# Causal attention: sums of the exponents by VectorE, values copied out of PSUM by ScalarE

## What was changed

The exponents no longer accumulate their sums. VectorE sums all eight heads of a tile with one reduction, placed ahead of the reciprocal, which waits for it (`o.after`). The copy of the values out of PSUM moves from VectorE to ScalarE, where it comes first in each slot, ahead of the exponents.

```diff
@@ scalar
                 for h in range(CHEADS):
                     ins = nc.scalar.activation(pr[:, i % 2, h, :], L[:, i % 2, h, :], ACT.Exp,
-                                               bias=top[:, i % 2, h:h + 1], accum_out=total[:, i % 2, h:h + 1])
+                                               bias=top[:, i % 2, h:h + 1])
                 ins.then_inc(s["exp"], 1)
 
-            slots(exponentials=(exponentials, 1), transposed=(transposed, 2))
+            def values(i):
+                act.wait_ge(s["vps"], i + 1)
+                if i >= 2:
+                    act.wait_ge(s["out"], i - 1)
+                nc.scalar.activation(vals[:, i % 2, :, :].rearrange("p a t -> p (a t)"),
+                                     psO[:, :, :].rearrange("p a t -> p (a t)"), ACT.Copy).then_inc(s["vals"], 1)
+
+            slots(values=(values, 3), exponentials=(exponentials, 1), transposed=(transposed, 2))
@@ vector
-            def values(i):
-                dve.wait_ge(s["vps"], i + 1)
-                if i >= 2:
-                    dve.wait_ge(s["out"], i - 1)
-                v.tensor_copy(vals[:, i % 2, :, :], psO[:, :, :]).then_inc(s["vals"], 1)
-
...
                 dve.wait_ge(s["exp"], i + 1)
                 if i >= 2:
                     dve.wait_ge(s["norm"], i - 1)
+                o.after(v.tensor_reduce(total[:, i % 2, :], pr[:, i % 2, :, :], AX, ALU.add))
                 v.reciprocal(inv[:, i % 2, :], total[:, i % 2, :]).then_inc(s["inv"], 1)
 
-            slots(values=(values, 3), mask_scores=(mask_scores, 0), add=(add, 3), invert=(invert, 1))
+            slots(mask_scores=(mask_scores, 0), add=(add, 3), invert=(invert, 1))
```

## What the kernel has to compute

```python
def _L3_attn_ref(x, W_q, W_k, W_v, W_o):
    Q = jnp.einsum('hjk,blj->bhlk', W_q, x)
    K = jnp.einsum('hjk,blj->bhlk', W_k, x)
    V = jnp.einsum('hjk,blj->bhlk', W_v, x)
    mask = jnp.triu(jnp.ones((S, S), dtype=bool), k=1)
    scores = jnp.einsum('bhik,bhjk->bhij', Q, K)
    scores = jnp.where(mask, -jnp.inf, scores)
    weights = jax.nn.softmax(scores / math.sqrt(d_key), axis=-1)
    weights = jnp.where(mask, 0.0, weights)
    values = jnp.einsum('bhij,bhjv->bhiv', weights, V)
    return jnp.einsum('hvk,bhlv->blk', W_o, values)
...
h = h + _L3_attn_ref(_layernorm(h, axis=-1), L3_attn_W_q, L3_attn_W_k, L3_attn_W_v, L3_attn_W_o)
```

## The kernel as it stood

| what | value |
|---|---|
| time, median of 3 | 2239.03 us (2238.84 to 2240.89) |
| the profiled execution: time, span | 2237.5 us, 2235.9 us |
| busy over the span: PE, DVE, ACT, POOL | 91%, 62%, 50%, 18% |
| the loop over tiles, first score matmul to last add | 1048.37 to 1098.45 us |
| 1073 to 1078 us, busy of 5.00: PE, DVE, ACT, POOL | 4.36, 3.45, 4.75, 2.44 us |
| mask starts of tiles 5 and 7 | 1074.34 and 1083.60 us (9.26 for two tiles) |
| eight exponents of one tile, with the reads of their sums | 1067.50 to 1070.67 us (3.17) |
| two ScalarE activations of 128x128 with a factor for each partition and no accumulated sum (L471), back to back; one alone | 0.68 us; 0.385 us |
| ScalarE copy of the transposed weights, 128x1024 (L1131) | 1.02 us |
| ScalarE copy of 128x512 out of PSUM (L1125) | 0.60 us |
| VectorE copy of the values, 128x512 (L1162) | 0.69 us |
| the 16 value matmuls of one tile at full clock (L1238) | 1.09 us |
| granted TensorE clock in 1058 to 1062, 1063 to 1068, 1068 to 1073 us | 0.50, 0.66, 1.00 |

### One profiled run, no edit

The page is one execution under the profiler, slowest core; times in us unless marked ns, Lnnn a source line. Parts: engine busy times, 40 slices in busy tenths (PEclk is TensorE's granted clock), DMA queues, the critical chain, the costliest instruction groups (busy, mean ns, idle before and its releaser), DMA issues. The chain is left out here.

```text
span 2235.9 us, 49595 instructions
## 1 busy us (share of the span) xinstructions
PE 2029.4 (91%) x21168; PEld 1395.7 (62%) x21168; DVE 1387.8 (62%) x2276; ACT 1121.8 (50%) x2032; POOL 407.2 (18%) x328
## 2 busy tenths in 40 slices
PE   6758858999799999875889999999999999999997
PEld 1122426878654444543767777777777777777776
DVE  6869764444346666365566676576676666666665
ACT  0046122232246666313556666666666666666664
POOL 0000042212100000002322122122222212222211
PEclk9989888999989999987999999999999999999998
DMA  9900022221050000001200010100101010010000
GB/s 387 423 11 0 23 72 78 78 78 41 3 165 0 0 0 0 17 10 46 121 1 4 21 39 23 39 24 1 39 24 38 23 39 1 23 39 1 1 1 10
DMA packets 24808, 108.70 MB, mean 49 GB/s; under 512 B 2729, under 2 KB 12105, under 8 KB 16825
## 3 DMA queue, kind: packets, MB, share of 16 engines
q1 hardware_dynamic: 24642, 106.25, 13.2%
HBM read 88.90 MB, written 0.56 MB: 40 GB/s over the span
## 5 line engine op out<-in xcount | busy, mean ns | idle before, releaser
L2762 PE MATMUL gh_psH<-gh_w,gh_zT 128*128 128x256 f32 x2048 | 488.7, 384 | 0.7 <-DVE g_hacc L2706 0.7
L2762 PEld LDWEIGHTS gh_psH<-gh_w,gh_zT 128*128 128x128 f32 x2048 | 376.7, 190 | 82.3 <-issue 38.4
L2561 POOL TENSOR_TENSOR gh_p<-gh_p,gh_tot 128x800 f32<-128x800 f32 x128 | 192.4, 1524 | 814.7 <-DVE gh_tot L2690 814.7
L2599 ACT ACTIVATE gh_sq<-gh_zT 128x2048 f32<-128x2048 f32 x64 | 237.5, 3710 | 2.5 <-DVE gh_dred L2641 2.5
L2731 PE MATMUL gh_psR<-g_xT,gh_qkv 128*128 128x256 f32 x960 | 225.7, 388 | 0.0
L2731 PEld LDWEIGHTS gh_psR<-g_xT,gh_qkv 128*128 128x128 f32 x960 | 170.2, 190 | 48.5 <-ACT gh_qT L2579 13.5
L2630 ACT ACTIVATE gh_pT<-gh_psR 100x512 f32<-100x512 f32 x256 | 139.1, 594 | 97.0 <-PE gh_psR L2771 97.0
L2579 ACT ACTIVATE gh_qT<-gh_psR 128x512 f32<-128x512 f32 x240 | 143.6, 598 | 75.9 <-PE gh_psR L2731 75.9
L2620 ACT ACTIVATE gh_zT<-gh_psS 128x512 f32<-128x512 f32 x128 | 72.7, 594 | 181.4 <-PE gh_psS L2835 181.4
L2688 DVE TENSOR_REDUCE gh_tot<-gh_p 128x16 f32<-128x1600 f32 x64 | 116.4, 1818 | 72.0 <-ACT gh_p L2613 72.0
L2677 DVE TENSOR_REDUCE gh_top<-gh_psS 128x16 f32<-128x1600 f32 x64 | 116.8, 1825 | 67.9 <-PE gh_psS L2793 66.9
(11 more groups left out here) (492 smaller groups left out, 3346.2 us busy)
## 6 DMA issues: line engine op xcount, KB each, us to landing
gene_ring<-in_genes SPq DMA_DIRECT2D x39, 1120.0 KB, 11.9
gh_w<-in_g_w SPq DMA_DIRECT2D x8, 2048.0 KB
delta_y_rolled<-delta_y SPq DMA_DIRECT2D x32, 448.0 KB
gh_qkv<-in_g_qkv SPq DMA_DIRECT2D x8, 1224.5 KB, 5.5
lstm_maskB<-lstm_mask_rows SPq DMA_DIRECT2D x4, 1024.0 KB, 13.8
lstm_w<-in_lstm SPq DMA_DIRECT2D x1, 2560.0 KB
lstm_w<-in_lstm SPq DMA_DIRECT2D x1, 2048.0 KB, 7.4
delta_w<-in_delta SPq DMA_DIRECT2D x1, 1408.0 KB, 7.1
```

The costliest lines, as they stand in the source:

```text
L2561: nc.gpsimd.tensor_tensor(PR[:, spans, :, :], PR[:, spans, :, :], tot[:, spans, :].unsqueeze(3).broadcast_to([P, SPANS // 2, 4, LATENT]), ...
L2599: a(SQ[:, :, :].rearrange("p n h -> p h n"), zT[:, t.v % 2, :, :, :].rearrange("p h r t -> p h (r t)"), ACT.Square).then_inc(s["sq"], 1)
L2762: ins = mm(psH[:, 0:FF2], zT[:, t.v % 2, h, :, :].rearrange("p r t -> p (r t)"), W1[:, t.out_group % 2, h, :], start=h == 0, stop=h == GHE ...
```

## Forecast, written ahead of the run

A loop of waits through output projection, add, reciprocal, GpSimd and transposes sets the pace: six turns +6.8 us, first sums +0.55, last copy 0.09 shorter, together +7.3 us. Predicted 2246.3 us, range 2243.3 to 2250.3.

## Measured

New time over old: 1.0054, so slower.

| | before | after |
|---|---|---|
| time, median | 2239.96 us (2238.84 to 2241.41, 4 runs) | 2253.22 us (2251.27 to 2255.31, 4 runs) |
| ratio to before | | 1.0054, 95% interval 1.0042 to 1.0067 |
| span of the profiled execution | 2235.9 us | 2249.7 us |
| start to the first mask of the loop | 1049.64 us | 1048.39 us |
| first mask to the end of the last add | 48.81 us | 59.64 us |

The kernel is slower by 13.3 us between the medians, 12.1 us by the ratio. The forecast was 7.3 us, with an upper end of 2250.3 us. Of the difference between the two traces 10.8 us lie in the loop over tiles, 4.2 us behind it, and -1.25 us ahead of it, where both kernels have the same code.

A forecast was written before the change was run, and what follows sets the result against it.

The forecast's parts named there:

- the length of a turn: In the loop over token tiles, one turn of the waits grows from 4.46 by 1.25 to 5.71 us; six turns +6.8 us.
- The small term for the start of the loop: The first tile's sums come about 0.55 us later: 1.25 of reduction, less 0.7 of faster exponents.
- ScalarE follows: ScalarE's own loop per tile, with the copy of the values added, takes some 5.2 us, so it keeps up with 5.71.
- The copy leaving VectorE saved nothing: The copy of the values (0.69 us) leaves VectorE, but stood where VectorE waited for TensorE anyway.
- the clock, taken as a symmetric 2 or 3 us: A step of TensorE's clock at another moment can move the kernel's time by 2 or 3 us either way.
- the stages behind simply start later: Stages after the tile loop are only shifted by its +7.3 us; no added time of their own was forecast.

## Afterwards

### Why the loop was forecast right and the size wrong

**Main cause.** The kernel became slower because the reduction of the sums, 1.21 us over 128x1024, stands in a closed chain: output projection, add to the stream, (now reduction,) reciprocal, GpSimd's multiplication, transposes, next output projection. No engine is full in it (of 4 us of the kernel after, 1084 to 1088, TensorE was busy for 2.82, ScalarE for 2.81 and VectorE for 2.53), so each microsecond in the chain is a microsecond for each tile. A turn went from 4.46 us (4.57 on average over six) to 5.71, which is about 7 of the 12 us. With the reduction alone and the copy left on VectorE the turn was also 5.71 us and the kernel took 1.0042 of the time before. With the reduction kept and VectorE's order changed, so that it no longer waits for the add, the turns fell to 5.05 to 5.39 us and the ratio to 1.0008.

**Right: the length of a turn.** The forecast was 4.46 + 1.25 = 5.71 us, from the same shape's reduction to a maximum. Measured 5.70 or 5.71, wherever the clock was full and VectorE free for the add. Six turns give 34.26 against 27.42 us, and with TensorE kept busy the loop grew by 6.92 us, where 7.3 had been forecast for the kernel. The small term for the start of the loop, +0.55 us, was not borne out: from the first mask to the second copy of transposes the kernel before took 16.94 us and the changed kernel 16.46 us in one execution and 16.88 us in another, as the moment of the clock's first rise differs too.

**Right: ScalarE follows.** The forecast gave ScalarE's own loop 5.2 us, below 5.71. With the reduction let past the add, five turns fell to 5.20 us on average, near that figure. But this held only because the exponents lost their accumulated sums: with the copy moved alone, and eight exponents taking some 3.1 us instead of 2.43, ScalarE's order made a turn 5.77 us long and the kernel took 1.0022 of the time before. The copy leaving VectorE saved nothing, as forecast.

**Wrong: the clock, taken as a symmetric 2 or 3 us, and "the stages behind simply start later".** This is the step that failed. The same chain that makes a turn longer leaves TensorE waiting: 1.3 us for each tile before its transposes, where it had been 0.42 at most, and 2.4 us and more in the last turns, where it had been 1.16. At 1070 to 1074, 1094 to 1098 and 1101 to 1105 us the clock was at 1.2 GHz, and four of the six turns took 6.47 to 7.40 us instead of 5.71: 38.51 us for six, 4.25 over the forecast (0.5 of them an add that waited for VectorE's maximum of the next tile, the rest the clock). The stages behind the loop did not only start later: they took 4.2 us longer in that execution. In another execution of the same kernel only one turn had a fall, 6.58 us, and the stages behind took 1.6 us longer. With idle transposes in the waits the clock stayed at 1.00, the six turns took 34.25 us, and the kernel was 6.1 us (3.8 to 8.3) slower than before instead of 12.1 (9.4 to 15.0). (The plain times are nearer, 2250.6 against 2253.2 and 2252.9 us, but the median of the kernel before moved by up to 4.5 us between these sets of runs. A second set of runs of the changed kernel gave 11.4 us, 8.3 to 14.6, and so begins where the interval with idle transposes ends: that the fillers keep the turns at 5.71 is shown in one trace, their worth in the whole time less sharply.) Such transposes in the kernel before, fewer for each tile, changed nothing (ratio 1.0004, 0.9995 to 1.0013). In the traces of the changed kernel the longer waits of TensorE moved its clock in one direction only, and the range should have been open on the slow side.

That a long wait between groups of matmuls lets the clock fall, so that the next group starts at half rate, is what the Trainium skill says in "TensorE: Matmul & The Clock Gate", section "HAM oscillation — how this bites in real kernels". The traces here agree in part: after a wait of 2.68 us the eight transposes took 1.97 us against 1.09 at the full clock, but after a wait of 2.41 us they took 1.97 us once and 1.09 us another time.

**Not settled: some microseconds outside the loop.** In the trace of the changed kernel the stretch behind the loop was 4.2 us above the trace of before; in another execution it was 1.6 us above it, and in a kernel with no loss in its loop (the kernel before with idle transposes) 2.1 us. The clock can account for up to 3.2 of the 4.2: the granted clock was 0.83 against 0.91 both in the first 20 us behind the loop and in the 20 us that begin 40 us behind it, by estimate at most 1.6 us at each place (0.08 of 20 us). The second of these lower values also stands in the kernel with no loss in its loop, so it need not come from the change; in the execution with 1.6 us both places had 0.91, and its cause is open. The layers ahead, with the same code, scattered by 5.1 us between traces.

The kernel before has a spread of its own that goes with the clock: of 25 executions, 15 with a mean granted clock of 0.954 to 0.956 took 2244.3 to 2247.6 us, and 10 with 0.957 to 0.959 took 2239.7 to 2241.9 us. The nine executions of the changed kernel had 0.953 to 0.957, while the four of the kernel before that they were first compared with (2238.8 to 2241.4 us) are as short as the second group. So of 11 to 13 us, 7 are the chain and some 1 to 4 the lower clock in the loop; how much of the rest belongs to the change was not separated from that scatter.

### What to carry to other kernels

Where every engine waits, look for the closed chain and ask of a new instruction whether it stands in it: the same reduction made a turn 5.71 us behind an add that it did not need and about 5.2 us ahead of it, while moving the copy off VectorE gained nothing. In a staggered loop the order of the parts on one engine is itself such a chain: a copy that waits, put ahead of the exponents, holds up all of them. When a change lengthens TensorE's waits, the price of a lower clock belongs on the slow side of the range.

### What the runs showed of the hardware

TensorE's clock fell in the loop after a wait of only 1.79 us: TensorE waited that long behind the score matmuls before the transposes at 1069.91 us, which then took 1.60 us instead of 1.09. Turns with waits of 1.3 us at 1076 to 1093 us passed at the full clock, and in another execution the same wait of 2.41 us came ahead of transposes of 1.09 us once and of 1.97 us once, so the length of one wait alone does not decide it.

Exponents of 128x128 on ScalarE follow each other at 0.29 us without an accumulated sum (eight in 2.43 us), and at 0.386 us with one (eight in 3.08 us, with the copy moved alone).

The same kernel, executed again, does not give one time: the kernel before took 2238.8 to 2247.6 us in 44 executions.
